# One eviction ahead of the second batch's projections, a paired eviction of turned tokens, and the third and fourth batch's preparation one step later

## The edit

The two turns of the second batch are put in another order on TensorE, and the eviction `xn1T` of that batch, as well as the claim ahead of its turn, no longer wait for `xn0`'s part. The turned `xn0` of batches 0 and 1 go to the two halves of one bank and leave in one 128x512 operation. The statistics of batches 2 and 3 go from step 0 to step 1, and their power, `xh`, `xn0`, turns and evictions one step on as well. On GpSimd `differences(0)` goes from step 2 to step 0 and `keys_apart(1)` from step 2 to step 3, behind that step's `less_max`. The bias product and `add_biases` go from step 2 to step 3.

```diff
--- before.py
+++ after.py
@@ -236,7 +236,7 @@
 
 
         XH_BANK = ["psB0", "psQ", "psP", "psP"]
-        XN0_BANK = ["psP", "psQ", "psP", "psP"]
+        XN0_BANK = ["psP", "psP", "psP", "psP"]
         QK_BANK = [None, "psQ", "psB1", "psB1"]
         V_BANK = ["psP", "psP"]
         MIX_K_BANK = ["psP", "psP"]
@@ -250,6 +250,9 @@
         LAST_MIDDLE_BANK = ["psS3", "psB1"]
         LAST_UP_BANK = [("psS0", "psS1"), ("psS2", "psB0")]
         LAST_DOWN_BANK = ["psQ", "psS3"]
+
+        def xn0_cols(b):
+            return slice(SEQ, 2 * SEQ) if b else slice(0, SEQ)
 
         def q_source(b):
             return bank["psQ" if b == 0 else QK_BANK[b]][:, 0:SEQ]
@@ -416,12 +419,13 @@
                     less_max(s, 0, 1, s_less01)
                     less_max(s, 3, 4, s_last3)
                 if s == 0:
+                    differences(0)
+                if s == 1:
                     power(2, BATCHES, 3)
-                if s == 1:
+                if s == 2:
                     norm0(2)
                     norm0(3)
-                if s == 2:
-                    differences(0)
+                if s == 3:
                     keys_apart(1)
                 if s == 5:
                     square(0)
@@ -452,7 +456,7 @@
             def turned(b):
 
                 act.wait_ge(s_xhps, b + 1)
-                if b:
+                if b >= 2:
                     act.wait_ge(s_xn0ps, b + 1)
                 nc.scalar.activation(xn1T[:, b], bank[XH_BANK[b]][:, 0:SEQ], ACT.Identity, scale=col(C_G1),
                                      bias=col(C_L1)).then_inc(s_xn1T, 1)
@@ -462,6 +466,12 @@
                 act.wait_ge(s_xn0ps, b + 1)
                 nc.scalar.activation(xn0T[:, b, 1:SEQ + 1], bank[XN0_BANK[b]][:, SEQ:2 * SEQ],
                                      ACT.Copy).then_inc(s_xn0T, 1)
+
+            def turned0_first():
+                act.wait_ge(s_fill, 2)
+                act.wait_ge(s_xn0ps, 2)
+                nc.scalar.activation(xn0T[:, 0:2, 1:SEQ + 1], bank["psP"][:].rearrange("p (b n) -> p b n", b=2),
+                                     ACT.Copy).then_inc(s_xn0T, 2)
 
             def queries(b):
                 act.wait_ge(s_qps, b + 1)
@@ -543,13 +553,11 @@
             for s in range(ALL_GROUPS):
                 g = s - TURN_LAG
                 if s == 0:
-                    turned0(0)
                     turned(1)
-                    turned0(1)
-                if s == 4:
+                    turned0_first()
+                if s == 5:
                     turned(3)
                     turned0(3)
-                if s == 5:
                     tanh_r(0)
                 if s == 6:
                     queries(2)
@@ -809,21 +817,20 @@
                     gate_down(0)
                 if s == 13:
                     gate_down(1)
-                if s == 0:
+                if s == 1:
                     for b in range(2, BATCHES):
                         token_stats(b)
                     for b in range(2, BATCHES):
                         token_means(b)
                     norm_args(2, BATCHES)
-                if s == 1:
+                if s == 2:
                     dve.wait_ge(s_rstd, 4)
                     norm1(2)
-                if s == 2:
-                    add_biases()
-                    norm1(3)
                 if s == 3:
                     mix(0, xkT, C_MK, s_xk, s_kps)
+                    norm1(3)
                     mix(0, xrT, C_MR, s_xr, s_rps)
+                    add_biases()
                 if s == 6:
                     product(0)
                 if s == 8:
@@ -897,10 +904,10 @@
                 ins.then_inc(s_xhps, 1)
 
             def turn_normed0(b):
-                ps = bank[XN0_BANK[b]] if b else claim(XN0_BANK[b], (s_xn0T, 1))
+                ps = bank[XN0_BANK[b]] if b else claim(XN0_BANK[b], (s_xn0T, 2))
                 pe.wait_ge(s_xn0[b], 1)
                 for t in range(TT):
-                    ins = turn(ps[:, SEQ + t * TILE:SEQ + (t + 1) * TILE], xn0[:, b, t])
+                    ins = turn(ps[:, xn0_cols(b)][:, t * TILE:(t + 1) * TILE], xn0[:, b, t])
                 ins.then_inc(s_xn0ps, 1)
 
             def project_qk(b):
@@ -1089,15 +1096,12 @@
                     weigh_values((s - 3) // 2)
                     turn_scores(s - TURN_LAG, 2)
                 if s == 0:
+                    turn_normed(1)
                     turn_normed0(0)
-                    turn_normed(1)
                     turn_normed0(1)
                     project_qk(1)
                 if s == 1:
                     project_v(0)
-                if s in (2, 3):
-                    turn_normed(s)
-                    turn_normed0(s)
                 if s == 4:
                     mix_k(0)
                 if s == 5:
@@ -1112,10 +1116,13 @@
                     mix_k(1)
                 if s == 1 or s % 2 == 0 and s:
                     turn_scores(s - TURN_LAG, 2)
-                if s == 2:
+                if s == 3:
                     weigh_bias()
                 if s == 4:
                     mix_r(0)
+                if s in (3, 4):
+                    turn_normed(s - 1)
+                    turn_normed0(s - 1)
                 if s == 5:
                     project_qk(2)
                 if s == 6:
```

## The program it belongs to

```python
xn = layernorm(x)                                  # no weights
# attention block, 16 heads of 8, on xn
a = layernorm(xn) * ln1_g + ln1_b
q, k, v = split(a @ in_proj_w.T + in_proj_b)
attn = softmax(q @ k.T / sqrt(8) + causal_mask(rel_pos))
x1 = xn + (attn @ v) @ out_w.T + out_b
s = x1 + relu((layernorm(x1) * ln2_g + ln2_b) @ w1.T + b1) @ w2.T + b2
# gate, on xn and xn shifted by one token
xr = mu_r * xn + (1 - mu_r) * xn_prev
xk = mu_k * xn + (1 - mu_k) * xn_prev
g = silu(sigmoid(xr @ W_r.T) * (square(relu(xk @ W_k.T)) @ W_v.T))
out = x + s * g
```

## The kernel as it stood

| | before |
|---|---|
| time, median of 3 executions | 101.34 us (100.79 to 103.73) |
| time of the profiled execution | 101.6 us |
| its span on the slowest core | 99.8 us (other cores 98.0 to 98.4) |
| TensorE (PE) busy | 90.6 us, 91% |
| VectorE (DVE) busy | 74.7 us, 75% |
| ScalarE (ACT) busy | 65.3 us, 65% |
| GpSimd (POOL) busy | 67.0 us, 67% |
| chain that ended last | PE 65%, DVE 19%, ACT 5%, issue 5%, DMA 3%, POOL 1% |

### Profiler output for the unedited kernel

One profiled execution on the slowest core, in us unless ns is written; L12 is line 12 of the kernel. 1 busy time (PEld: TensorE's weight loads), 2 busy tenths in 40 slices (PEclk: granted clock), 3 DMA queues, 4 the chain that ended last, 5 costly groups with the idle time before them and its releaser, 6 DMA issues.

```text
span 99.8 us, 2787 instructions; the slowest of 8 cores (98.0 to 99.8 us)
## 1 busy us (share of the span) xinstructions
PE 90.6 (91%) x933; PEld 67.4 (68%) x933; DVE 74.7 (75%) x383; ACT 65.3 (65%) x149; POOL 67.0 (67%) x93
## 2 busy tenths in 40 slices
PE   5957869899999999999999999999999996999790
PEld 2325448586776779777676896888698664787680
DVE  4474688899996858999999788775886697066261
ACT  5023286799986976878978784679573996660520
POOL 7568568979624668894888697729860968922920
PEclk9997599999999999999999999999999999999999
DMA  2988994000000000000000000000010010000011
GB/s 55 154 162 264 334 358 202 9 0 0 0 3 7 0 0 3 7 0 0 3 7 0 0 0 10 0 0 0 24 35 0 0 56 0 7 3 0 0 53 53
DMA packets 3214, 4.51 MB, mean 45 GB/s; under 512 B 256, under 2 KB 2432, under 8 KB 3200
## 3 DMA queue, kind: packets, MB, share of 16 engines
q1 hardware_dynamic: 3200, 4.34, 15.3%
HBM read 3.81 MB, written 0.52 MB: 43 GB/s over the span
## 4 chain that ended last, share of the span: by engine, by line
PE 65%; DVE 19%; ACT 5%; issue 5%; DMA 3%; POOL 1%; ACTq 0%; POOLq 0%; DVEq 0%
PE psB L878 17%; DVE score L692 11%; PE psQ L1008 9%; PE psS L969 7%; PE psS L966 6%; PE psP L1047 6%; DMA xin<-in_x 3%; PE psS L1038 2%; ACT prob L514 2%; PE psQ L1038 2%; PE psP L1038 2%; PE psS L1062 2%; PE psB L913 2%; PE psP L878 1%; DVE score L704 1%
## 5 line engine op out<-in xcount | busy, mean ns | idle before, releaser
L692 DVE CUSTOM_DVE_ANT_0 score<-psS,relA 128x128 f32<-128x128 f32 (+1 forms) x128 | 36.9, 352 | 9.1 <-PE psS L969 9.1
L344 POOL TENSOR_TENSOR score<-negmax,score 128x256 f32<-128x256 f32 (+2 forms) x34 | 26.1, 789 | 16.2 <-DVE negmax L692 16.2
L514 ACT ACTIVATE prob<-psB 128x512 f32<-128x512 f32 x48 | 27.0, 594 | 11.4 <-PE psB L878 11.0
L878 PE MATMUL psB<-cst,score 128*128 128x128 f32 x192 | 28.0, 280 | 1.3 <-ACT prob L514 0.9
L878 PEld LDWEIGHTS psB<-cst,score 128*128 128x128 f32 x192 | 20.7, 141 | 9.5 <-issue 5.6
L506 ACT ACTIVATE score<-score,negmax 128x128 f32<-128x128 f32 (+1 forms) x54 | 20.9, 452 | 2.8 <-DVE negmax L692 2.8
L1008 PE MATMUL psQ<-prob,vst 128*32 128x256 f32 (+1 forms) x256 | 12.1, 329 | 0.0
L969 PE MATMUL psS<-kM,qT 32*128 32x256 f32 x128 | 11.4, 397 | 0.0
L966 PE MATMUL psS<-kM,qT 32*128 32x128 f32 x128 | 10.1, 332 | 1.4 <-DVE score L704 0.7
L692 DVE DVE_READ_ACCUMULATOR2_ANT negmax<- 128x1 f32 x128 | 10.4, 82 | 0.0
L1008 PEld LDWEIGHTS psQ<-prob,vst 128*32 128x32 f32 x256 | 7.2, 109 | 4.1 <-issue 1.3
(11 more groups left out here) (129 smaller groups left out, 140.8 us busy)
## 6 DMA issues: line engine op xcount, KB each, us to landing
relA<-in_rel_qk SPq DMA_DIRECT2D x4, 512.0 KB, 9.3
cst<-in_consts SPq DMA_DIRECT2D x1, 704.0 KB, 10.0
xin<-in_x SPq DMA_DIRECT2D x4, 128.0 KB, 6.0
out<-yo SPq DMA_DIRECT2D x3, 128.0 KB, 1.9
cst<-in_consts SPq DMA_DIRECT2D x1, 256.0 KB, 8.8
cst<-in_consts SPq DMA_DIRECT2D x1, 200.5 KB, 3.9
out<-yo SPq DMA_DIRECT2D x2, 64.0 KB, 1.6
```

Of the source, the lines that this page charges most:

```text
L344: ins = nc.gpsimd.tensor_tensor(rows, top, rows, ALU.subtract)
L514: nc.scalar.activation(prob[:, g % HELD, i], bank[f"psB{i % 2}"][:], ACT.Exp).then_inc(s_prob, 1)
L692: ins = nc.vector.tensor_tensor_reduce(out=score[:, g % 2, j, keys], in0=bank[f"psS{j}"][:, keys], in1=relA[:, n % HEADS, SEQ - (t + 1) * ...
L878: return nc.tensor.transpose(dst, src, ident)
```

## Expected

The prediction took TensorE's late arrival at steady work as the bound: 1.15 + 0.76 - 0.7 = 1.2 us late at step 5, taken as +1.0 us after later gaps, giving 102.3 us, range 100.3 to 103.6 us.

## On the chip

Slower: a run takes 2.2% more time than it did.

The changed kernel is slower: the ratio of its times to those of the kernel before is 1.022, with a 95% interval of 1.0165 to 1.0275 (median of six executions 103.0 us, lowest 102.5; the lowest of before is 100.8). The ratio compares the fast executions of the two kernels alone, since the plain median of all six of before, 103.4 us, holds slow ones. The forecast was +1.0 us; the middle of the measured interval is +2.2 us.

A forecast was written before the change was run, and what follows sets the result against it.

The forecast's parts named there:

- the row maxima of step 1 start about 1.0 us earlier: Step 1: second batch's projections, waiting only for xn1T, start about 1.0 us earlier, as do scores and row maxima.
- GpSimd's subtraction of step 2 hardly moves: Step 2 on GpSimd: later statistics delay row maxima and power, so the subtraction's end at 22.25 us hardly moves.
- `xn0`, subtraction and keys behind it: GpSimd behind step 2's subtraction: 1.78, 1.61 and 1.90 us, so the masked keys are ready at 27.5 us.
- 1.15 stood in the sum: Second batch's first scores, at 26.28 us before, wait for masked keys: 1.1 to 1.2 us late, summed as 1.15.
- The fourth batch's two turns: Step 4 on TensorE: two additional turns, 2 x 0.38 = 0.76 us, added to the lateness.
- some 0.7 us that the scores of step 5 had waited for VectorE: Step 5 on TensorE: scores waited up to 31.07 us for VectorE; some 0.7 us was subtracted from the lateness.

## Afterwards

### Why the prediction was wrong

The direction was right and the size was not: +1.0 us was forecast, +2.2 us measured (ratio 1.022, 1.0165 to 1.0275). Spans below are medians over the cores at full granted clock, 98.3 us before and 100.5 us after; other times are those of core 0, which was at full clock in both kernels.

The main cause of the slowdown is the new place of GpSimd's masked keys of batch 1 (`keys_apart(1)`), behind the subtraction of step 3 and with the later statistics ahead of it: they end at 26.57 us instead of 23.52. This works on two engines at once. TensorE's first scores of batch 1 wait for the keys and start 1.97 us late, and VectorE's product `on` (128x128, both inputs in SBUF) stands held beside GpSimd's operation, 1.87 us instead of 0.59. Moving the keys alone in the kernel before costs 1.3 us of the span; putting them early in the changed kernel gives 1.1 us back. The second cause is work that was moved onto VectorE's list of step 3, the normalised tokens `xh` of batch 3 (0.52 us to the next start) and the bias sum `bo` (0.20 us). The row maxima of step 3 start at 21.61 us, against 21.66 before, and those of step 4 2.20 us late.

- The forecast had the row maxima of step 1 start about 1.0 us earlier, with the projections of batch 1. This step failed. The projections came 0.65 us earlier, but the row maxima only 0.11 us (13.87 to 13.76), as they wait for the second part of `relA`; this holds on four of the eight cores, and of the others, which waited for TensorE's scores, cores 2, 3 and 4 started them 0.3 to 0.5 us earlier than before. With that part loaded sooner the row maxima start at 12.88 and the changed kernel's span is 0.7 us shorter; with the new order of turns alone, and nothing moved, the span is 98.1 us against 98.3, so the gain was hardly there to be lost. It was read from rows of a core on which the mean granted clock was 0.75 in that stretch (10.5 to 14.3 us; 0.50, the 1.2 GHz level, from 9.5 to 12.0), and on which VectorE did not wait for that load.
- It said that GpSimd's subtraction of step 2 hardly moves. Mis-sized: since the early start did not come, the statistics behind step 1, and GpSimd's power that waits for them (18.14 to 19.78 us), push its end from 20.66 to 21.35 us, 0.7 us later. `xn0`, subtraction and keys behind it took 1.80, 1.62 and 1.90 us, 5.3 in all, as forecast. Hence 1.97 us of lateness for the first scores where 1.15 stood in the sum; 0.1 of the difference is in the sum itself, which had the keys ready at 22.25 + 5.29 = 27.54 us, and that is 1.26 behind the first scores' 26.28.
- The fourth batch's two turns, 0.76 us in the forecast, were added in step 4. They cost less: their rows overlap, and from the start of the first to the scores of step 5 it is 0.53 us (30.66 to 31.19). TensorE came to those scores 2.41 us late (31.19 against 28.78), 0.44 more than at the first scores of batch 1.
- It subtracted some 0.7 us that the scores of step 5 had waited for VectorE. This step failed too: only 0.2 us came back, from 2.41 us late to 2.20. The 0.7 us were the distance between two starts, in which TensorE stood idle for 0.21 us only. And the term took VectorE as unmoved. The forecast had no held operation in it, and left out that `xh` of batch 3 and `bo` now stand ahead of the row maxima of step 4. VectorE was 2.20 us late by itself, ending its work for step 4 at 31.63 us, just when TensorE was in the scores of step 5. With the keys early but the same GpSimd operation repeated at the old place, TensorE was early, VectorE held, and the span went back from 99.4 to 100.9 us: VectorE held is enough for the loss, without late keys.

The hold is what the Trainium skill, "SBUF — State Buffer", section "SBUF: two separate sides", states: the port pair that VectorE and GpSimd share is "an exclusive lock, not a bandwidth split", taken for a whole instruction, and VectorE needs it for operations with two inputs in SBUF while GpSimd reads SBUF. The trace agrees: `on` (two SBUF inputs), which started 0.17 us after the keys, ended 0.14 us after them, while the row maxima, with one input in PSUM, took their usual 0.28 and 0.41 us beside GpSimd's subtractions.

With the keys early, the changed kernel's span is still 1.1 us above before. Some 0.55 us of this is a new hold that came with their early place: beside them a 128x4 operation of VectorE's statistics took 0.71 us instead of 0.17. The stretch from the row maxima of step 3 to those of step 4 is 0.66 us longer than before, which is about `xh` and `bo`.

What stays open: the share of `xh` and `bo` was read from rows and not run by itself. Whether TensorE's wait for the keys would cost the same without the hold was not run either; an estimate from rows: with the keys early, TensorE took 1.01 us from the scores of step 5 to the turns behind them (30.07 to 31.08) without a wait; from its arrival at 31.19 us that gives 32.20, against 30.34 in the kernel before, so some 1.9 us late on TensorE's path alone. If that holds, curing one of the two alone would not have cured the other.

### What to carry to other kernels

An operation that is moved costs where it lands, on its own engine's list and on the neighbour's: beside a GpSimd operation of 1.9 us on SBUF, VectorE's operations with two SBUF inputs waited for its end (1.87 us instead of 0.59, 2.38 instead of 0.74), even where nobody read GpSimd's result. Work that sits in a gap made by a load is free there, and has to be priced again when it is moved out of the gap. An earlier start is worth nothing until the next reader's other waits have been looked at, on a core that is not disturbed. When a slack is subtracted in a sum, take the idle time and not the distance of two starts, and follow the engine that grants it through the change as well.

### What the runs showed of the hardware that had not been expected

- One extra GpSimd operation of 1.95 us in idle time lengthened a VectorE product from 0.74 to 2.38 us, and the span by 1.7 us.
- VectorE's `on` (128x128, two SBUF inputs) takes 0.29 us with GpSimd idle; the 0.59 us of the kernel before were already partly a hold, by the end of GpSimd's subtraction (25.08 us, `on` ended at 25.23).
- An operation with one SBUF tensor input and scalars per token was lengthened too: two tiles of `xh` in step 2 took 1.53 us before, ending 0.08 us after GpSimd's difference `dx` (21.66 us), and 1.43 us after, ending 0.34 us after GpSimd's subtraction (21.35 us), where two tiles take 0.59 us otherwise. As it is in both kernels, it is no part of the loss.
